# A four-layer attention and expert kernel: first work brought forward, layernorm statistics behind each residual, attention loops written out one tile deeper

### What does this kernel compute?

```python
def _layernorm(x, axis=-1, eps=1e-05):
    m = jnp.mean(x, axis=axis, keepdims=True)
    v = jnp.var(x, axis=axis, keepdims=True)
    return (x - m) / jnp.sqrt(v + eps)
...
    # L0: 16 heads of 8, additive mask, softmax (L3: 16 heads of 64, no mask)
    logits = jnp.einsum('bhqd,bhkd->bhqk', q, k) * scale
    logits = logits + attentionMask[None, None, :, :]
    attn = jax.nn.softmax(logits, axis=-1)
    out = jnp.einsum('bhqk,bhkd->bhqd', attn, v)
...
    x = x + _L0_xattn_ref(_layernorm(x, axis=-1), ctx_1024, ctx_1024, fside_SxS2_0, ...)
    x = x + _L0_ffn_ref(_layernorm(x, axis=-1), ...)
    ...
    x = x + _L3_xattn_ref(_layernorm(x, axis=-1), ctx_1024, ctx_1024, ...)
    x = x + _L3_ffn_ref(_layernorm(x, axis=-1), ...)
```

### What was edited?

- Start: x comes in two halves; ctx and the first weights are sent from ScalarE's queue; the expert weights are queued ahead of the padding. GpSimd makes six constants, then `const`; the rest (`later_constants`) follow the first layer's power, and a second count of `const` tells of them. VectorE's `setup` moves into the first `route`, between xn and the wait for the router. `table_try` makes ScalarE load its table early.
- Keys of layer 0: VectorE masks the projection in TensorE's bank by four groups of heads (`mask_keys0`), TensorE multiplies in four 32-row matmuls per half of the batches (`keys0`), ScalarE and VectorE share the copies; the second half is made inside the tile loop.
- Statistics: `tile_stats(t)` stands behind the residual of a tile (or behind a half of x that is loaded or added), each instruction waited for; `variances` adds eps.
- First and last attention are written out without loops; TensorE turns pr of tile t between turning and scoring tile t+2; in layer 3 turn and values are one tile further back (`back`); the residual comes two tiles back.
- Router: the first four tiles' matmuls wait for the first copy only. `normalise` on GpSimd loses its loop.

```diff
@@ SP
-            sp.dma_start(x[:, :, :], x_in.rearrange("(t p) d -> p t d", p=P)).then_inc(S("x_in"), 16)
-            sp.dma_start(ctx_sb[:, :], ctxT).then_inc(S("ctx_in"), 16)
+            x_t = x_in.rearrange("(t p) d -> p t d", p=P)
+            sp.dma_start(x[:, 0:4, :], x_t[:, 0:4, :]).then_inc(S("x_in"), 16)
+            sp.dma_start(x[:, 4:8, :], x_t[:, 4:8, :]).then_inc(S("x_back"), 16)
...
-            sp.dma_start(x[:, :, :], xd_t).then_inc(S("x_back"), 16)
+            sp.dma_start(x[:, 0:4, :], xd_t[:, 0:4, :]).then_inc(S("x_in"), 16)
+            sp.dma_start(x[:, 4:8, :], xd_t[:, 4:8, :]).then_inc(S("x_back"), 16)
@@ POOL
+                elif layer == 0:
+                    clear_values(0)
+                    rsqrt(0)
+                    later_constants()
@@ PE
+            def keys0(half):
+                pe.wait_ge(S("kblk"), half + 1)
+                for i in range(4):
+                    rows0 = slice(32 * i, 32 * i + 32)
+                    if half:
+                        pe.wait_ge(S("a_sb") if i < 2 else S("kblk"), i + 1)
+                    pe.matmul(bank[4 + i][:, :], aw0_sb[rows0, 0, :], kblk[rows0, 1, half * 512:(half + 1) * 512],
+                              start=True, stop=True).then_inc(S("kmm"), 1)
...
+                back = 1 if layer == 3 else 0
+                for t in range(-2, T + 1):
+                    if layer == 0 and t == -1:
+                        keys0(1)
+                    if t + 2 < T:
+                        turn_x(G0 + t + 2, t % 2)
...
+                    if 0 <= t - back < T:
+                        turn(G0 + t - back, (t - back) % 2)
+                    if t + 2 < T:
+                        scores(G0 + t + 2, t % 2, (t + 2) // 2)
+                    if layer != 3 and t >= 1:
+                        turn_out(G0 + t - 1, (t - 1) % 2)
+                    if 0 <= t - back < T:
+                        values(G0 + t - back, (t - back) % 2, (t - back) // 2)
+                    if layer != 3 and t >= 1:
+                        project(G0 + t - 1, (t - 1) % 2)
...
-                pe.wait_ge(S("f_xTc"), 2 * (layer + 1))
                 pe.wait_ge(S("wr_in"), 64)
                 for t in range(T):
+                    if t % 4 == 0:
+                        pe.wait_ge(S("f_xTc"), 2 * layer + t // 4 + 1)
@@ ACT
+                for t in range(-2, T + 1):
+                    if t + 2 < T:
+                        x_out(G0 + t + 2, t % 2)
...
+                    if 0 <= t - back < T:
+                        turned(G0 + t - back, (t - back) % 2)
+                    if layer != 3 and t >= 1:
+                        out_turned(G0 + t - 1, (t - 1) % 2)
+                    if 0 <= t + 1 < T:
+                        exp(G0 + t + 1, (t + 1) % 2)
...
+            act.dma_start(ctx_sb[:, :], ctxT).then_inc(S("aw0_in"), 16)
+            act.dma_start(aw0_sb[:, :, :], aw0).then_inc(S("aw0_in"), 16)
             act.wait_ge(S("const"), 1)
+            copy(table_try[:, :], neghalf[:, 0:1])
@@ DVE
+            def tile_stats(t):
+                chain(dve.bn_stats(st6[:, t, :], x[:, t, :]))
+                chain(dve.bn_aggr(mv[:, t, :], st6[:, t, :]))
+
+            def variances(n):
                 dve.tensor_scalar(ve[:, :], mv[:, :, 1], EPS, None, ALU.add).then_inc(S("ln_var"), 1)
+                if n == 0:
+                    mask_keys0()
                 dve.wait_ge(S("ln_rstd"), n + 1)
...
+                for t in range(-2, T + 2):
+                    if t + 2 < T:
+                        norm_x(G0 + t + 2, t % 2, t + 2)
+                    if layer == 0 and t == -2:
+                        keys0()
+                    if layer == 3:
+                        if 0 <= t < T:
+                            den(G0 + t, t % 2)
+                    else:
+                        if 0 <= t - 1 < T:
+                            norm_out(G0 + t - 1, (t - 1) % 2, t - 1)
+                        if t >= 2:
+                            residual(G0 + t - 2, t % 2, t - 2)
+                    if 0 <= t + 1 < T:
+                        softmax_in(G0 + t + 1, (t + 1) % 2)
+                    if layer == 3 and t >= 2:
+                        residual(G0 + t - 2, t % 2, t - 2)
+                    if t >= 2:
+                        dve.wait_ge(S("at_res"), G0 + t - 1 + CREDIT)
+                        tile_stats(t - 2)
...
+                    if b >= 1:
+                        batch_stats(b - 1)
                 residual(B - 1)
-                dve.wait_ge(S("res2"), 8 + T)
+                batch_stats(B - 1)
...
+                if layer == 0:
+                    setup()
                 dve.wait_ge(S("router"), layer + 1)
...
                     for c in range(2):
                         chain(dve.tensor_tensor(x[:, 4 * h:4 * h + 4, :], ysum[:, c, 4 * h:4 * h + 4, :], x[:, 4 * h:4 * h + 4, :], ALU.add))
+                    for t in range(4 * h, 4 * h + 4):
+                        tile_stats(t)
```

More of the change, by code:

```diff
@@ L293, in load_weights @@
                 sp.dma_start(unit_view(layer, slot), fw[layer][u]).then_inc(S(f"w_in{slot}"), 16)
+            for u in range(4):
+                load_weights(0, u, u)
             sp.wait_ge(S("rowpad"), 1)
@@ L300, in _ @@
                          ).then_inc(S("padded"), 16)
-            for u in range(4):
-                load_weights(0, u, u)
             rowd0_t = rowd0.rearrange("(t p) c -> p t c", p=P)
@@ L468, in clear_values @@
                     return
+                chain(pool.memset(Vb[:, 0:B * H * (n + 1)], 0.0))
                 chain(pool.memset(v[0:64, :, :, 0, n:n + 1], 1.0))
@@ L548, in normalise @@
                             pool.wait_ge(S("pnorm"), t + 1)
-                        with pool.Fori(0, T // 2) as i:
-                            for j in range(2):
-                                normalise(2 * i + j, j, None)
+                        for t in range(T):
+                            normalise(t, t % 2, None)
                 if layer in route_layers():
@@ L1239, in copy, with keys0, values0 @@
                 return act.activation(dst, src, ACT.Copy)
+            def keys0(half, groups):
+                for i in groups:
+                    act.wait_ge(S("kmm"), 4 * half + i + 1)
+                    copy(A[:, 2 * half:2 * half + 2, 4 * i:4 * i + 4, :],
+                         bank[4 + i][:, :].rearrange("p (b j k) -> p b j k", b=2, j=4)).then_inc(S("a_sb"), 1)
+            def values0():
+                act.wait_ge(S("vclear"), 1)
+                act.wait_ge(S("vproj"), 1)
+                v = vview(0)
+                src = bank[3][:, :].rearrange("p (b c s n) -> p b c s n", b=B, c=PAIRS, s=2)
+                for s in range(2):
+                    copy(v[64 * s:64 * s + 64, :, :, s, 0:ND[0]], src[64 * s:64 * s + 64, :, :, s, :]).then_inc(S("v_sb"), 1)
             def prep(layer):
@@ L1744, in attention1 @@
                     residual(b)
-                dve.wait_ge(S("res2"), T)
+                    dve.wait_ge(S("res2"), 2 * b + 2)
+                    for t in range(2 * b, 2 * b + 2):
+                        tile_stats(t)
             def attention2():
@@ L1777, in residual, with batch_stats @@
                                                  op0=ALU.mult, op1=ALU.add).then_inc(S("res2"), 1)
+                def batch_stats(b):
+                    dve.wait_ge(S("res2"), 8 + 2 * b + 2)
+                    for t in range(2 * b, 2 * b + 2):
+                        tile_stats(t)
                 norm_x(0)
@@ L2074, in add_out @@
                     chain(ins)
+                    for t in range(4 * c, 4 * c + 4):
+                        tile_stats(t)
             for name in ("at_lg", "at_xn", "at_xT", "at_xTc", "at_p", "at_res", "at_on", "at_ot", "at_otc",
@@ L2080, in _ @@
             dve.wait_ge(S("const"), 1)
-            setup()
-            dve.wait_ge(S("x_in"), 16)
+            dve.tensor_reduce(hm4[:, :], hm8[:, :].rearrange("p (i j) -> p j i", i=4), AX.X, ALU.add).then_inc(S("hm4"), 1)
+            for t in range(T):
+                if t % 4 == 0:
+                    dve.wait_ge(S("x_back") if t else S("x_in"), 16)
+                tile_stats(t)
             for layer in range(4):
@@ L2085, in _ @@
                     if layer == 2:
-                        dve.wait_ge(S("x_back"), 16)
-                    stats(2 * layer)
+                        for t in range(T):
+                            if t % 4 == 0:
+                                dve.wait_ge(S("x_back") if t else S("x_in"), 32)
+                            tile_stats(t)
+                    variances(2 * layer)
                     attention2() if layer == 2 else attention1() if layer == 1 else attention(layer)
@@ L2091, in _ @@
                 if layer in route_layers():
-                    stats(2 * layer + 1)
+                    variances(2 * layer + 1)
                     route(layer)
```

271 lines of the change are left out of this document (98 added, 173 removed).

### Where does the old version spend its time?

One profiled execution on the slowest core, in us unless ns is written; L12 is line 12 of the kernel. 1 busy time (PEld: TensorE's weight loads), 2 busy tenths in 40 slices (PEclk: granted clock), 3 DMA queues, 4 the chain that ended last, 5 costly groups with the idle time before them and its releaser, 6 DMA issues.

```text
span 757.3 us, 7336 instructions
## 1 busy us (share of the span) xinstructions
PE 491.4 (65%) x2438; PEld 301.5 (40%) x2440; DVE 303.0 (40%) x754; ACT 176.8 (23%) x366; POOL 182.1 (24%) x194
## 2 busy tenths in 40 slices
PE   1788842267925886664678816758997978650883
PEld 1265631244712444442345513433333535440562
DVE  1755546501243454477122212645442067531221
ACT  1432300022410311200132312302113533300431
POOL 6400000074570000000355531000002623314232
PEclk9997755577976897585899975959999999955897
DMA  7700000032440000101266520000103020003200
GB/s 233 270 1 0 1 29 2 1 83 89 164 128 1 0 1 1 32 0 29 60 198 198 151 60 1 1 0 1 33 30 148 1 90 0 0 1 110 65 13 4
DMA packets 29459, 42.15 MB, mean 56 GB/s; under 512 B 7060, under 2 KB 23581, under 8 KB 29298
## 3 DMA queue, kind: packets, MB, share of 16 engines
q1 hardware_dynamic: 24466, 35.46, 14.2%
q0 software_dynamic: 4960, 6.27, 4.0%
HBM read 33.31 MB, written 9.12 MB: 56 GB/s over the span
## 4 chain that ended last, share of the span: by engine, by line
PE 44%; DVE 19%; issue 12%; POOL 9%; DMA 8%; ACT 7%; another core or an unknown queue 0%; POOLq 0%; DVEq 0%; ACTq 0%; SPq 0%
DMA residual<-eo,idx 4%; PE bank L653 3%; PE bank L982 3%; PE bank L747 3%; DMA xgr<-rows,idx 2%; PE bank L990 2%; PE bank L1027 2%; DVE ind L1941 2%; PE bank L1031 2%; POOL pr L545 2%; PE bank L682 2%; PE bank L887 2%; PE bank L1023 2%; DVE PT L1723 2%; PE bank L903 2%
## 5 line engine op out<-in xcount | busy, mean ns | idle before, releaser
L457 POOL TENSOR_TENSOR rstd<-ve,neghalf 128x8 f32<-128x8 f32 x8 | 13.2, 1652 | 211.2 <-DVE ve L1562 211.1
L1239 ACT ACTIVATE PT<-bank 128x512 f32<-128x512 f32 x48 | 27.2, 596 | 74.9 <-PE bank L667 54.3
L653 PE MATMUL bank<-A,xaT 128*128 128x512 f32 (+1 forms) x64 | 37.6, 718 | 7.5 <-ACT xaT L1239 7.5
L448 POOL TENSOR_TENSOR kblk<-projT,hm 128x512 f32<-128x512 f32 x16 | 16.7, 1041 | 85.5 <-ACT projT L1239 85.4
L520 POOL DMA_INDIRECT residual<-eo,idx x16 | 25.3, 1579 | 36.6 <-DMA residual<-eo,idx 21.0
L2027 DVE SCALAR_TENSOR_TENSOR PT<-bank,xgr,sg 128x512 f32<-128x512 f32 x16 | 12.0, 751 | 51.8 <-ACT sg L1470 51.8
L491 POOL DMA_INDIRECT A<-rows,from_row x20 | 19.2, 960 | 53.1 <-DVE from_row L1875 47.3
L903 PE MATMUL bank<-ind,ones_bf 128*128 128x56 bf16 (+1 forms) x160 | 12.9, 240 | 29.3 <-DVE ind L1941 29.3
L982 PE MATMUL bank<-pr,wbig 128*128 128x320 f32 x64 | 26.1, 497 | 7.4 <-issue 6.7
L513 POOL DMA_INDIRECT xgr<-rows,idx x16 | 15.9, 991 | 58.4 <-DVE idx L1889 53.8
L2056 DVE TENSOR_TENSOR PT<-bank,sg 128x352 f32<-128x352 f32 x15 | 7.9, 525 | 49.8 <-ACT sg L1504 49.8
(11 more groups left out here) (368 smaller groups left out, 1152.5 us busy)
## 6 DMA issues: line engine op xcount, KB each, us to landing
wbig<-in_fw SPq DMA_DIRECT2D x16, 768.0 KB
wbig<-in_fw SPq DMA_DIRECT2D x8, 544.0 KB, 5.3
wbig<-in_fw SPq DMA_DIRECT2D x8, 512.0 KB
wbig<-in_aw SPq DMA_DIRECT2D x1, 2048.0 KB, 10.0
sorted_rows<-rowpad SPq DMA_DIRECT2D x1, 1950.0 KB, 15.6
Vb<-sorted_rows SPq DMA_DIRECT2D x3, 650.0 KB, 5.5
wbig<-in_fw SPq DMA_DIRECT2D x8, 192.0 KB
choices<-rowpad SPq DMA_DIRECT2D x1, 1024.0 KB, 17.9
```

Source lines behind the costliest of these rows:

```text
L448: pool.tensor_tensor(out=kblk[:, c % 2, 0:512].rearrange("p (b h k) -> p b h k", b=B, h=2), in0=projT[:, c % 2, :].rearrange("p (b k) -> p ...
L653: mm = pe.matmul(bank[2 * j + c][:, :], xaT[:, j, :], A[:, b, 8 * c:8 * c + 8, :].rearrange("p h k -> p (h k)"), start=True, stop=True)
L1239: return act.activation(dst, src, ACT.Copy)
```

### How fast was the old version?

| | us |
|---|---|
| runs | 761.37, 761.84, 765.79; median 761.84 |
| profiled execution | 759.42 |
| its span, first to last instruction | 757.3 |
| PE, DVE, ACT, POOL busy | 491.4, 303.0, 176.8, 182.1 |
| start to the first tile of the first attention | 28.17 |
| first attention | 28.17 to 98.40 |
| last attention | 605.85 to 666.98 |
| mean granted TensorE clock | 0.81 |

### Did it help?

New time over old: 0.950, so faster.

The changed kernel takes 724.64 us (median of 4 runs, 721.43 to 731.87); the kernel before 763.5 us. The ratio is 0.950 (95% interval 0.943 to 0.958). Forecast were 721 us and a range of 709 to 736.

What follows compares the result with a forecast made beforehand. No engine was taken to fill the span: a chain of waits through five engines bound it, TensorE holding 44%. Terms summed to -40.1 from 759.4, 719.3 as profiled, 721 us in the median's scale; range 709 to 736.

Steps and rivals of the forecast that it cites:

- Start: Kernel start to the first softmax: halved x and deferred constants bring softmax 0 from 35.7 to 20.0 us, -15.7.
- First attention: Reordered steps, TensorE binding at 5.57 us a tile: -13.7 over seven steps, tail -2, lower clock +4.2.
- rival 1: First attention: the clock holds, with no lower stretch; 717 us, chance 0.17.
- signs of being wrong: pr's transposes awaiting the exponential (first attention), an idling sum (last), VectorE's constants ending after the router, statistics far from 0.5.
- Ends of layers: Behind each layer's last residual: only one or two tiles' statistics remain before the add, -6.2 over four layers.
- Router by halves: Router in four layers: starts beside the last copy of xnT, saving nearly all of the 0.69 us idle, -2.6.
- Where chaining costs: Waited-for statistics behind the choices (+1.6), the reload (+1.2) and in the third attention (+1.4); layer 2 nothing: +4.2.
- Last attention: Exponential no longer waits for GpSimd's division, VectorE binds: 5.2 us a tile for 6.38, -8.3 over seven steps.
- 2 (the clock's share stays): First attention: 36% of the time stays at the lower level, +8 instead of +4.2; 725 us, chance 0.15.
- 4 (the chain stays): Last attention: exponential still waits for a division, 6.4 a tile, statistics add 0.5 each; 733 us, chance 0.06.
- 5 (low clock throughout): First and last attention: TensorE drops to the lower level and stays there, slower than before; 773 us, chance 0.03.
- 3 (transfers): Start: first loads share a few microseconds and the weights land 3 to 5 late; 725 us, chance 0.1.

Runs made afterwards that it cites:

- filler transposes: Kernel with grouped statistics and banks freed first, plus transposes nobody reads in TensorE's waits at the start and in the first attention's tail: 705.4 us, ratio 0.922.
- the experiment: Changed kernel with the router's matmuls waiting for both copies of xnT again: 730.60 us (one execution).
- residual one tile back: Changed kernel, but in the first attention VectorE adds the residual of tile t-1 behind the softmax, as before: 724.08 us (one execution).
- the old order: Changed kernel with TensorE scoring tile t+2 ahead of pr's transposes again, and no extra tile of distance in the last attention: 748.68 us, ratio 0.986.

### Why was the prediction right, point by point?

The total was right to 0.5%, and partly by luck: errors of both signs met.

*Start* (-15.7, measured -14.1; with the other profiles -13.7 to -16.0). The first xa met its forecast. What I left out was the clock: I priced the scores at the full level, and TensorE had been idle up to 6 us. They took 1.98 us, as priced, in three of the seven other profiles of that start without filler transposes, and softmax 0 was then done at 19.7 to 20.0; with 3.78, as here, it was 21.6 to 22.0. So whether this term came out was chance. The first half of the keys' matmuls, taken as 2.5, took 2.09.

*First attention* (-9.5 with the clock, measured -16.5). Two steps failed, both to the good. I summed TensorE's step from lengths of rows, 5.57. A matmul's length contains time that the next one overlaps when nothing is waited for: a transpose of 0.27 delays its successor by 0.11 (45.91 to 46.02). Its own step is 5.0, so VectorE binds with the 5.33 that I had given it as 5.4. And the allowance of 4.2 for the clock was not needed between the softmaxes, where rival 1 came true. That is luck in part: of six other profiles with this order and residual three kept 1.00 there, and three had 0.93 to 0.98 (38.04 us in the second execution of this kernel). Of my signs of being wrong two show in part; here pr's transposes wait for the exponential 0.40 to 0.48 us in three of the eight tiles and 1.42 before the last, not in the others. The clock's loss came due elsewhere: in the first scores, and in the tail (-2 forecast, -0.3 measured, values at 3.55 as before).

The Trainium skill, "TensorE: Matmul & The Clock Gate", section "Loop structure matters more than you think", has matmuls stay warm that follow each other closely; 1.00 over 36 us agrees, and so does the tail with its gaps filled. The fall to 0.50 in the second execution, behind a gap of 0.44 us, it does not foretell.

*Ends of layers* (-6.2, measured -6.1): right in each layer.

*Router by halves* (-2.6, measured -3.8): the term was mis-sized. The wait of 0.69 was not all; the experiment gives the other 0.2 to the overlap with the transposes. VectorE's constants end at 75.96 + 0.16 = 76.12 and its read of the router's result starts at 76.20, so they are just covered, as said, and took 3.9 us, of which I counted 4.

*Where chaining costs* (+4.2, measured +2.2 + 0.8 + 2.0 = 5.0, of which some 3 are its own). Behind the choices, the first add and eps, in the changed kernel and then before:

```profile
189.63 2.48 DVE L2037 TENSOR_TENSOR x<-lg,x 128x512 f32<-128x512 f32 x2 [6.62 <-DMA lg<-choices]
...
198.74 0.17 DVE L1556 TENSOR_SCALAR ve<-mv 128x8 f32<-128x8 f32 x1
```

```profile
222.21 5.68 DVE L2020 TENSOR_TENSOR x<-lg,x 128x512 f32<-128x512 f32 x4 [7.45 <-DMA lg<-choices]
...
230.28 0.17 DVE L1562 TENSOR_SCALAR ve<-mv 128x8 f32<-128x8 f32 x1
```

That is 9.11 us for 8.07, +1.0 and not +1.6 or +2.2. In the third attention the mean clock fell from 0.72 to 0.68; a profile with the same statistics at 0.72 (residual one tile back) has 46.1 us for 44.9, +1.2. A pair costs 0.545, not 0.50, but part of the pairs is covered. The rule of the Trainium skill ("VectorE: DVE Perf Modes", "The DRAIN you can't avoid"), by which a semaphore adds nothing between two Vector operations, would by my estimate have made this near 1; the trace spoke against it, and a pair costs 0.545 waited for and 0.29 in the sweep of the earlier trace rows.

The step that failed is "In layer 2 they lie under the key blocks of the last attention, at nothing". I named the work that hides them and not what starts that work: a semaphore that VectorE raises behind the statistics. Measured +5.6, and gone when the semaphore is raised first.

*Last attention* (-8.3, measured -9.5): right, 5.09 for the forecast 5.2. VectorE does not quite bind: exponential and VectorE's work are equal to a tenth, and so the statistics cost nothing there. The other sign, a sum that idles, shows only where work of VectorE is missing: 0.87 in the first three steps, 0.45 in the last two.

*The rivals.* 2 (the clock's share stays), 4 (the chain stays) and 5 (low clock throughout) did not happen; the old order showed what 4 would have cost, 45.10 us from the first sum to the last for 35.77, without the 4 for statistics that I added to it: they lie in the wait there too. For 3 (transfers) the weights' matmul starts at 6.04, behind aw_sb, but that is not what the first xa waits for.

### What carries over to other kernels?

When an instruction is put in front of another, ask first whether a semaphore is raised behind it, and who starts on that: work is hidden only if its cover doesn't wait for it. Put statistics into a wait of the engine that takes them, as groups of like instructions with one wait, not after each producer by principle. An engine's own step is measured from start to start in a stretch where it waits for nothing; a sum of lengths is too long.

### What did the runs show of the hardware?

The granted clock reads 1.00 from 10.29 to 21.57, though the four matmuls of the first scores take 3.78 us there and 1.88 later: at the very start the length of a known instruction tells the level, not that column.

VectorE's `less` took 1.90 us beside GpSimd's multiplies before and takes 0.29 now that GpSimd is idle beside it; a copy of 96x4 went from 1.86 to 0.15, all others kept their length within 0.01, and the whole set fell from 7.2 to 3.9 us. That GpSimd is the cause was not tried apart.

One stretch of the same kernel differs by 8 us between executions (149.8 and 141.9); in the longer one its scatter-adds take 5.3 to 5.7 us for about 4. What lengthens them was not tried.
